# Two-layer attention and FFN kernel: a quantised network unrolled with other orders inside it, and weight products issued in another stage

## The diff under test

1. **Weight products.** The L691 products are issued by TensorE at the end of step 35 of the graph attention, the transposes of `cT` at the end of step 36, the products with `kcqT` at the end of step 38. ScalarE's copies of them are at steps 36, 37 and 39, each behind what that step had. Banks 0 to 3 are used for all. `dT`'s transposes and all that follows stay where they were, behind the rank products.
2. **First integers.** `ff_first` (with the rounding in it, and without the copy of L1694) runs for tiles 0 to 5 in steps 3 to 8 of the last sequence's attention, and for 6 and 7 in the network. The statistics of the third sequence move from step 5 to 4. Transposes in and their ScalarE copies are at steps 5 to 9 for tiles 0 to 4.
3. **The network.** No hardware loops. `ff_in` is in two halves, the second being the last 512 columns of x3; the transposes back of tile n stand between the halves of tile n+2. The product with `norm_w` is VectorE's, right after the gating. The orders of ScalarE and VectorE are new, `gated`, `weighed`, `tmp2` and `r2` have two buffers, and `q1`, `q1T`, `yt` and the small columns one for each tile.

```diff
 (TensorE, graph attention)
+                if s == PAIRS + 3:
+                    weight_products()
+                if s == PAIRS + 4:
+                    product_transposes()
+                if s == PAIRS + 6:
+                    second_products()
 (TensorE, network)
+            def ff_in_first(n):
                 pe.wait_ge(f_q1T, n + 1)
+                if n >= 2:
+                    pe.wait_ge(f_g_ready, 2 * (n - 1))
+                ff_in_part(n, 0, 0, 512, 0, 0)
+                ff_in_part(n, 0, 512, HID - 512, 2, 0)
+                ff_in_part(n, 1, 512, HID - 512, 2, HID - 512).then_inc(f_a_mm, 1)
+            def ff_in_second(n):
+                ff_in_part(n, 1, 0, 512, 1, 0).then_inc(f_a_mm, 1)
+            def ff_back_transposes(n):
+                pe.wait_ge(f_q2, n + 1)
+                pe.wait_ge(f_q1T, min(n + 5, NT))
...
-            with pe.Fori(1, B - 1) as b:
-                for t in range(TB):
-                    ff_back_transposes(b * TB + (t - 1), 1 - t)
-                    ff_in(b * TB + (t + 1), 1 - t)
-                    ff_out(b * TB + (t - 1), 1 - t)
-                    ff_in_transposes(b * TB + (t + 2), t)
...
+            for n in range(NT):
+                if n + 2 < NT:
+                    ff_in_first(n + 2)
+                ff_back_transposes(n)
+                if n + 2 < NT:
+                    ff_in_second(n + 2)
+                ff_out(n)
+                if n + 5 < NT:
+                    ff_in_transposes(n + 5, n + 1)
 (ScalarE, network)
+            for n in range(-2, NT):
+                if n >= 0:
+                    ff_back_evac(n)
+                if n + 2 < NT:
+                    ff_relu(n + 2)
+                if 0 <= n + 1 < NT:
+                    ff_integers(n + 1)
+                if n + 2 < NT:
+                    ff_square(n + 2)
+                if n >= 0 and n + 5 < NT:
+                    ff_in_evac(n + 5)
 (VectorE: attention of the last sequence, then the network)
-                if j in (2, 3, 5):
+                if j in (2, 3, 4):
...
+                if 3 <= j <= 8:
+                    ff_first(j - 3, base)
+            for n in range(-2, NT + 1):
+                if 0 <= n + 1 < NT:
+                    ff_largest(n + 1, base)
+                if n == -1:
+                    att_add(B - 1)
+                    dve.wait_ge(x3_ready, B + 1)
+                    layernorm_stats(B - 1, base, f_veps, keep_at=B - 1)
+                if n >= 1:
+                    ff_result(n - 1)
+                if 0 <= n + 1 < NT:
+                    ff_mean(n + 1)
+                    ff_second(n + 1, base)
+                if n in (0, 1):
+                    ff_first(6 + n, base)
+                if n + 2 < NT:
+                    ff_gate(n + 2, base)
 (GpSimd)
-                pool.tensor_tensor(weighed[:, :], gated[:, :], nwb[:, :], ALU.mult).then_inc(f_w_ready, 1)
```

More of the change, by code:

```diff
@@ L227, in piece @@
             spot[0] += n
[L228 removed]
+            assert spot[0] <= 4352 or lo >= 4352 + HID and spot[0] <= 16384
             x = arena[:, lo:spot[0]]
@@ L234, in build @@
         r1 = piece([HID])
-        r2 = piece([HID])
-        gated = piece([HID])
-        tmp2 = piece([HID])
+        r2 = piece([2, HID])
+        squares = piece([HID])
         tmp1 = piece([D])
-        q1 = piece([2, D], BF16)
-        q1T = piece([2, KT * P], BF16)
         q2T = piece([2, 6 * P], BF16)
@@ L243, in build @@
         q2 = piece([2, HID], BF16)
[L244 to L247, removed]
+        yt = piece([NT, D])
+        spot[0] = 8192
+        q1 = piece([NT, D], BF16)
+        q1T = piece([NT, KT * P], BF16)
+        gated = piece([2, HID])
+        weighed = piece([2, HID])
+        tmp2 = piece([2, HID])
+        is1 = sb("is1", [P, NT])
+        is2 = sb("is2", [P, NT])
         fstat = sb("fstat", [P, B, 6])
         fveps = sb("fveps", [P, B, TB])
[L250 to L257, removed]
+        amax1 = sb("amax1", [P, NT])
+        amax2 = sb("amax2", [P, NT])
+        scl1 = sb("scl1", [P, NT])
+        scl2 = sb("scl2", [P, NT])
+        ms = sb("ms", [P, NT])
+        msq = sb("msq", [P, NT])
+        rms = sb("rms", [P, NT])
         unround = sb("unround", [P, 1])
@@ L683, in _ @@
             mm.then_inc(logit_mm, 1)
[L688 to L694, removed]
             pe.wait_ge(sel_ready, 1)
@@ L703, in _ @@
             mm.then_inc(rank_mm, 1)
[L705 to L721, removed]
-                                           start=t == 0, stop=t == 1, tile_position=(0, h % 2 * CD))
-                mm.then_inc(dT_mm, 1)
             for q in range(2):
@@ L924, in ff_in_transposes @@
                 mm.then_inc(f_q1T_mm, 1)
-            def ff_in(n, g):
-                pe.wait_ge(f_q1T, n + 1)
-                pe.wait_ge(f_g_ready, max(n, 1) if isinstance(n, int) else n)
-                for u in range(2):
-                    for lo, w, bk, c in ((0, 512, u, 0), (512, HID - 512, 2, u * (HID - 512))):
-                        i = 0
-                        for part in range(3):
-                            for k in range(KT):
-                                mm = pe.matmul(bank[3 * g + bk][:, c:c + w], q1T[:, g, k * P:(k + 1) * P],
-                                               w13p[:, part, k, u * HID + lo:u * HID + lo + w],
-                                               start=i == 0, stop=i == 5)
-                                i += 1
-                mm.then_inc(f_a_mm, 1)
@@ L941, in ff_back_transposes, with ff_in_part @@
-            def ff_back_transposes(n, g):
-                pe.wait_ge(f_q2, n + 1 + 1)
-                pe.wait_ge(f_q1T, min(n + 3, NT) if isinstance(n, int) else n + 3)
+            def ff_in_part(n, u, lo, w, bk, c):
+                i = 0
+                for part in range(3):
+                    for k in range(KT):
+                        mm = pe.matmul(bank[3 * (n % 2) + bk][:, c:c + w], q1T[:, n, k * P:(k + 1) * P],
+                                       w13p[:, part, k, u * HID + lo:u * HID + lo + w],
+                                       start=i == 0, stop=i == 5)
+                        i += 1
+                return mm
```

341 lines of the change are left out of this document (135 added, 206 removed).

## What the kernel has to compute

```
xq  = quant(layernorm(x))            # s = 127 / max|x| of the row; round, clip to -128..127, / s
x1, x3 = split(xq @ w13.T)           # 2 x 704
inner  = rmsnorm(relu(x1)^2 * x3) * norm_w
out    = quant(inner) @ w2.T         # 704 -> 256
```

## The kernel as it stood

| | us |
|---|---|
| median of three runs | 561.38 |
| the profiled execution | 559.47 |
| its span, first to last instruction | 557.7 |
| TensorE busy in it | 473.2 (85%) |
| VectorE busy | 361.8 (65%) |
| ScalarE busy | 270.8 (49%) |
| GpSimd busy | 152.2 (27%) |

### Its profile

The page is one execution under the profiler, slowest core; times in us unless marked ns, Lnnn a source line. Parts: engine busy times, 40 slices in busy tenths (PEclk is TensorE's granted clock), DMA queues, the critical chain, the costliest instruction groups (busy, mean ns, idle before and its releaser), DMA issues.

```text
span 557.7 us, 9833 instructions
## 1 busy us (share of the span) xinstructions
PE 473.2 (85%) x3261; PEld 316.0 (57%) x3268; DVE 361.8 (65%) x1107; ACT 270.8 (49%) x678; POOL 152.2 (27%) x225
## 2 busy tenths in 40 slices
PE   3797899988658999999988699999999976977784
PEld 2464566665317644775546476766767744745453
DVE  4799999999639920222684666465465387479972
ACT  2487788977314512332114456366266355254652
POOL 0000000011150002903567544243243244123211
PEclk9999999999868999999989799999999999999898
DMA  8990000000140232992327300000000000000000
GB/s 215 313 192 23 1 3 1 2 1 2 45 112 2 47 135 69 273 268 89 87 64 90 36 0 2 1 1 1 1 2 1 1 1 1 1 1 19 18 11 28
DMA packets 28369, 30.14 MB, mean 54 GB/s; under 512 B 4673, under 2 KB 26402, under 8 KB 28066
## 3 DMA queue, kind: packets, MB, share of 16 engines
q1 hardware_dynamic: 25554, 24.74, 16.1%
q0 software_dynamic: 1536, 4.20, 4.3%
q10 hardware_dynamic: 1232, 0.60, 0.4%
HBM read 26.38 MB, written 3.15 MB: 53 GB/s over the span
## 4 chain that ended last, share of the span: by engine, by line
PE 58%; DVE 21%; issue 8%; POOL 6%; ACT 5%; DMA 1%; ACTq 0%; DVEq 0%; POOLq 0%
PE bank L763 5%; PE bank L867 5%; PE bank L845 4%; PE bank L818 4%; PE bank L857 4%; PE bank L833 4%; POOL arena L1898 4%; DVE work L1415 3%; PE bank L777 3%; PE bank L588 3%; PE bank L935 3%; PE bank L599 2%; DVE work L1422 2%; PE bank L795 2%; PE bank L608 2%
## 5 line engine op out<-in xcount | busy, mean ns | idle before, releaser
L1202 ACT ACTIVATE work<-bank,nmx 128x256 f32<-128x256 f32 x128 | 58.9, 472 | 57.5 <-DVE nmx L1666 57.4
L1909 POOL TENSOR_SCALAR work<-work,R 128x256 f32<-128x256 f32 x128 | 60.9, 492 | 61.3 <-DVE R L1678 61.2
L1415 DVE CUSTOM_DVE_ANT_0 work<-bank,Nw 128x256 f32<-128x256 f32 x128 | 46.5, 420 | 7.5 <-PE bank L574 7.4
L1666 DVE TENSOR_REDUCE nmx<-bank 128x2 f32<-128x512 f32 x64 | 41.1, 685 | 11.5 <-PE bank L845 11.4
L845 PE MATMUL bank<-work 64*128 64x256 f32 x256 | 42.5, 412 | 3.1 <-ACT work L1202 3.0
L857 PE MATMUL bank<-halves,kvb 128*64 128x256 f32 x256 | 35.8, 398 | 9.0 <-DVE halves L1657 9.0
L1898 POOL DMA_INDIRECT arena<-eout,idx x32 | 31.8, 995 | 30.8 <-DMA eout<-work 21.5
L1058 ACT ACTIVATE bank<-bank 128x512 f32<-128x512 f32 x64 | 34.9, 595 | 9.4 <-PE bank L574 9.4
L833 PE MATMUL bank<-ident,work 128*128 128x128 f32 x256 | 34.7, 280 | 4.7 <-POOL work L1909 4.6
L588 PE MATMUL bank<-ident,work 128*128 128x128 f32 x256 | 35.9, 285 | 0.9 <-ACT work L1065 0.9
L1065 ACT ACTIVATE work<-bank 128x512 f32<-128x512 f32 x64 | 35.0, 601 | 3.4 <-PE bank L588 3.4
(11 more groups left out here) (219 smaller groups left out, 939.7 us busy)
## 6 DMA issues: line engine op xcount, KB each, us to landing
work<-in_wg SPq DMA_DIRECT2D x16, 176.0 KB, 3.6
work<-in_wu SPq DMA_DIRECT2D x16, 176.0 KB, 4.2
work<-in_wd SPq DMA_DIRECT2D x16, 176.0 KB
arena<-in_wq SPq DMA_DIRECT2D x1, 2048.0 KB, 10.9
arena<-in_woT SPq DMA_DIRECT2D x1, 2048.0 KB, 18.4
eout<-work SPq DMA_DIRECT2D x16, 128.0 KB, 3.3
arena<-in_kcqT SPq DMA_DIRECT2D x1, 1536.0 KB, 20.4
arena<-in_w13T SPq DMA_DIRECT2D x1, 1408.0 KB, 8.2
```

Of the source, the lines that this page charges most:

```text
L1202: act.activation(E2[:, j % 2, t, h, :], bank[h][:, t * S:(t + 1) * S], ACT.Exp, bias=nmx[:, j % 2, h, t:t + 1], accum_out=S2[:, j % 2, h, ...
L1415: dve.tensor_tensor_reduce(L[:, i % 4, t, :], bank[XB[i % 4]][:, t * S:(t + 1) * S], maskN[:, g, t, :], 1.0, -3.4e38, ALU.add, ALU.max, M[ ...
L1909: pool.tensor_scalar(E2[:, j % 2, t, h, :], E2[:, j % 2, t, h, :], R2[:, j % 2, h, t:t + 1], 1.0, ALU.mult, ALU.mult).then_inc(en2_ready, 1)
```

## Timing with the edit

The edit saved 0.55% of the run time.

The changed kernel takes 557.48 us in the median of nine runs (556.07 to 558.91), the kernel before, run beside it, 561.29 us in nine. The ratio is 0.9945 with a 95% interval of 0.9927 to 0.9964: a gain of 0.4 to 0.7%, small but clear of the noise. The prediction was 557.8.

The account below looks back on a forecast made before the run. Bounds: a chain in graph attention's tail and in attention's last batch, VectorE's work in the network. Terms -5.3 + 8.2 + 1.0 - 7.5 = -3.6 us gave 557.8 us on the median, forecast range 554.5 to 560, wider range 551.5 to 564.

Parts of the forecast that it names:

- -5.3 predicted: Tail of graph attention: weight products moved into TensorE's idle time bring the dispatch 5.3 us earlier, bounds 2.8 and 6.1.
- the half clock behind the rank products: Tail of graph attention: longer TensorE idle ahead of the rank products puts 1.6 us of work at half clock, costing 0.8 us.
- Rival E: Tail of graph attention: logits stay at half clock and routing is delayed; gain 2.8 us, total 560.3; chance 0.12.
- +8.2 and +1.0 predicted: Last attention batch: four more sets of first integers cost 8.2 us, TensorE's half clock there 1.0 us more.
- the step of 5.96 us: Last attention batch: each step with a set of first integers takes 5.96 us, any waiting included.
- rival A: Last attention batch: idle time partly covers the new sets, 1 us each, no half clock; total 552.6; chance 0.15.
- Rival B: Last attention batch: TensorE falls to half clock, costing 5.5 us; total 562.3; chance 0.17.
- Rival D: Attention's new sets: VectorE's four wide ops each wait for a GpSimd op, 5.6 us more; total 563.4; chance 0.03.
- -7.5 predicted: Network: reordered engines and weighing on VectorE make it 7.5 us shorter, bounds 9 and 0.
- The two lost steps: Network: two steps of 8.5 to 9 us, transposes back waiting for q1T's copy while first integers 6 and 7 run.
- The ring of 6.3 us: Network: without first integers, VectorE's ring of 6.3 to 6.4 us and TensorE's of 6.3 set each tile's step.
- Rival C: Network: ScalarE's and VectorE's orders hold each other, 8.5 us a tile, not 6.3; total 566.6; chance 0.08.

Follow-up runs that it names:

- e0: The changed kernel measured once more with no edit, against the kernel before: 556.48 us, ratio 0.9924.
- e5: Changed kernel plus 34 unused transposes on TensorE, in its idle time between the logits' transposes and the rank products: 556.61 us, ratio 0.9931 to the kernel before.
- e3: Changed kernel with the 64 second products (with kcqT) and dT's copies moved behind the transposes of the logits: 552.90 us, ratio 0.9850 to the kernel before.
- e2: Changed kernel with only tiles 0 and 1 quantised in attention, the other six in the network: 551.70 us, ratio 0.9809 to the kernel before.
- e6: Changed kernel with the product with norm_w back on GpSimd, into two buffers: 560.40 us, ratio 0.9997 to the kernel before.
- e7: Changed kernel with both halves of ff_in of tile n+2 ahead of the transposes back of tile n: 560.50 us, ratio 0.9996 to the kernel before.
- e10: As e9, but tiles 0 to 3 quantised in attention (steps 4 to 7) and 4 to 7 in the network: 545.50 us, ratio 0.9735 to the kernel before.
- e4: Changed kernel with each set of first integers ahead of the inverse instead of behind it: 552.03 us, ratio 0.9830 to the kernel before.
- e9: Changed kernel with only tiles 0 and 1 quantised in attention, ahead of the inverse, and second products behind the logits' transposes: 543.21 us, ratio 0.9697 to the kernel before.

## Afterwards

### Why the prediction was right

**The total** was right by its parts: every term of the sum came within 1 us, so the agreement is not two large errors that cancel. The misses (+0.8, +0.2 and -0.3) and 0.2 us outside the three places make the profiled span 2.8 us shorter, not 3.6. That the medians differ by 3.8, nearer to the forecast, is in part luck: the nine runs of e0, the same kernel, lie between 554.63 and 559.44 us.

**1. Weight products: -5.3 predicted, -4.5 measured.** In front all went as reckoned: logits at 162.32 (163.05 predicted) and full clock in 3.61 us (3.5). The mis-sized term is the half clock behind the rank products. I gave it 0.8 us; in after the granted clock was 0.55 to 0.50 from 168 to 178 and it cost 2.5, by the comparison with e5; in the four executions where it was short it cost 0.9. Over the seven executions that have this tail unchanged the dispatch is at 186.06 in the mean, 5.0 earlier. Rival E (logits at half clock, tail delays routing) is out.
I saw that the idle ahead of the rank products grows ("some 5" us) and stopped there. e3 shows what it meant: 3.8 us of products that had been put in front of the logits could stand in it.

**2. First integers in attention: +8.2 and +1.0 predicted, +9.4 measured.** The batch began at 431.65 and not at 435.84; counted from its start, the predicted copies of steps 4 to 9 would come at 450.3, 456.7, 462.7, 468.6, 474.6 and 478.9. They came at 450.26, 457.10, 463.04, 469.01, 474.96 and 480.36. Only the last is over half a microsecond off: the clock was 0.57 from 475 to 478, and the products of L862 took 1.98 us. So the step of 5.96 us, read from one step of before, held in each of the new ones, and rival A (attention covers its work) is out: e2 takes the four sets away and gets 8.6 us. Rival B (half clock, 5.5 us) happened in small: granted clock 0.90 in the mean, 0.58 from 451 to 454. TensorE was busy 4.4 us longer in the batch, but of this the steps show only 1.5 us by step 9: the rest fell into idle time that the sets had made. 

Rival D is out as a size, but its mechanism is there. The rounding ops take 0.52 and 0.45 us beside GpSimd, 0.35 and 0.29 away from it. That is 0.33 us a set, not 1.4, and it was in the 5.96 us already. The Trainium skill (SBUF — State Buffer, "Who interferes with whom") has a VectorE scalar op in a two-port mode and a GpSimd op exclude each other for the whole instruction, and the ends of the ops here agree with it. Timeline of after, one of the four GpSimd ops and a rounding op, then of before's network, the weighing and the normalising op:

```profile
461.70 0.47 POOL L1863 TENSOR_SCALAR work<-work,R 128x256 f32<-128x256 f32 x1
461.80 0.52 DVE L1668 TENSOR_SCALAR arena<-xln,scl 128x256 f32<-128x256 f32 x1
```

```profile
528.14 1.68 POOL L1935 TENSOR_TENSOR arena<-arena 128x704 f32<-128x704 f32 x1 [4.10 <-DVE arena L1713]
528.32 1.65 DVE L1695 TENSOR_SCALAR xln<-X,fnow 128x256 f32 x1
```

Both VectorE ops end 0.15 us behind GpSimd's (462.32 against 462.17, 529.97 against 529.82), though one GpSimd op is 0.47 us long and the other 1.68. So it is with each of the 83 such ops of 256 columns in the thirteen traces that took more than 0.43 us and in which a GpSimd op of 256 or 704 columns ended: 0.14 to 0.15 us. VectorE's op waits for the rest of the GpSimd op under way. Next to ops of 0.47 to 0.50 us that rest costs 0.17 us, next to the weighing some 1.25, and this is what part 3 took away: the normalising op, 1067 ns in the mean before, is 0.41 us in after's network (L1675 at 503.75).

Three prices of the prediction have no working in its rows: D's 1.4 us a set (four waits for a whole L1909 op would be 1.9), B's push of up to 1.4 us a step (its own 6.9 against 5.96 gives 0.9), and the bound of 2.75 us a set. The sum uses none of them.

**3. The network: -7.5 predicted, -7.8 measured.** Steps predicted at 14.0, 21.2, 30.3, 38.8, 45.1 and 51.4 from the first network product; measured at 14.1, 20.9, 31.8, 38.5, 44.8 and 51.1. The two lost steps are there, for the reason given (in e0 as 9.3 and 10.0 us, with waits of 2.68 and 1.74 us for the copy of `q1T`): TensorE was to be idle from 23.4 to 26.0 for the copy of q1T, and L958 at 508.36 (26.0) has waited 2.68 us for ScalarE L1211, that copy. That this idle is followed by half clock I had not put in: L968 behind it takes 3.25 us and not 2.23, and the step 10.94. It was given back in the next, which was 6.7 and not 8.5. The ring of 6.3 us is there in the second half, with the wait for the root at 0.67 us and the weighing at 892 ns. Rival C is out. e6 and e7 show that both edits of this part were needed: without either the ring is 6.9 or 7.3 us.

What I did not weigh is part 2 and part 3 against each other. A set costs 2.15 us in attention (8.6 over four), and 1.0 in the network (4.2 over four, e2): there two of the four lie at the start, where e10 shows 1.15 us each, the others lengthen a step by 2.0, and in return the wait of 2.68 us for the copy of `q1T` is gone. That this wait goes because e2 asks for `q1T` of n+3 and not of n+5 is read from the source and was not tried by itself.

### What to carry to other kernels

Filling idle time of a stage pays only if the idle time isn't inside its chain: read the chain of one step first (here exponentials, inverse, copy, largest), and put extra work on an engine where that engine waits for the chain, ahead of the waiting instruction and not behind it (e4: 1.4 us a step for a swap of two calls), and only as much as the wait holds (e10). After work is pulled forward, look at the gap it leaves behind: of what was moved, the part that delays nothing belongs there (e3). And when a change is a sum of terms of both signs, undo each by itself even if the total is as predicted: the best version here (e9, 0.9697) is the change less its second part, with the second products moved and the sets ahead of the inverse.

### What the runs showed of the hardware

- The times of one program's executions follow their granted clock closely. e6's twelve runs go from 558.40 us at 0.963 to 563.09 at 0.954, e7's from 558.05 at 0.963 to 563.92 at 0.945. I had taken the clock for a property of the program's gaps; the same gap of 5.1 us was followed by `nT` products of 5.57 us in one execution of the changed kernel and 3.95 in another. What decides it was not tried. It may be why e5's median gained so little.
- VectorE's op of 128x256, begun beside a GpSimd op, ended 0.14 to 0.15 us behind it in all 83 cases in which it was lengthened: its price is the rest of the GpSimd op, from 0.17 us (beside products with the inverse) to some 1.25 (beside the weighing).
